# The last block of a vision tower: two tiles of 128 tokens in each step instead of one

## What was changed

The block takes tiles 2u and 2u + 1 together in step u: 13 steps (the last with one tile), written out, with no hardware loop. Buffers are twice as wide and still have two slots. Where an operation has no operand for each tile, one instruction covers both tiles (the residual add, the two float16 splits, the maximum, the gates, the final add, the store); the statistics, the normalization and the exponentials stay one for each tile, with one semaphore signal for the two. The lags shrink from 0 to 7 down to 0 to 5, the order of the stages on each engine changes, and `make_gates` becomes a tensor_tensor with a broadcast operand.

```diff
-    c.gated = sb("gated", [P, 2, P])
+    c.gated = sb("gated", [P, 2, 2, P])
...
+FINAL_STEPS = -(-TILES // 2)
...
-        xb = sb("x_with_bias", [P, 2, DC, P])
-        stats = sb("stats_h", [P, 2, 6])
-        mean_var = sb("mean_var_h", [P, 2, 2])
-        var_eps = sb("var_eps_h", [P, 2])
-        rstd = sb("rstd_h", [P, 2])
-        x3 = sb("x3", [P, 2, D])
...
-        ps_x = psum("ps_x_back", [P, 2, 512])
-        ps_t = psum("ps_x3_t", [P, 2, 512])
-        ps_m = psum("ps_mixed", [P, 2, MIX])
-        ps_g = psum("ps_gated_t", [P, 2, P])
-        ps_b = psum("ps_out", [P, 2, 512])
+        xb = sb("x_with_bias", [P, 2, DC, 2 * P])
+        stats = sb("stats_h", [P, 2, 2, 6])
+        mean_var = sb("mean_var_h", [P, 2, 2, 2])
+        var_eps = sb("var_eps_h", [P, 2, 2])
+        rstd = sb("rstd_h", [P, 2, 2])
+        x3 = sb("x3", [P, 2, 2, D])
...
+        ps_x = psum("ps_x_back", [P, 2, 2, D])
+        ps_t = psum("ps_x3_t", [P, 2, 2, DC, P])
+        ps_m = psum("ps_mixed", [P, 2, 2, MIX])
+        ps_g = psum("ps_gated_t", [P, 2, 2, P])
+        ps_b = psum("ps_out", [P, 2, 2, D])
...
+        def tiles_in(u):
+            return min(2, TILES - 2 * u)
+
+        def all_steps(*stages):
+            deepest = max(lag for lag, _ in stages)
+            for j in range(FINAL_STEPS + deepest):
+                for lag, stage in stages:
+                    if 0 <= j - lag < FINAL_STEPS:
+                        stage(j - lag, (j - lag) % 2, tiles_in(j - lag))
+
...
-            def store(t, s):
-                rows = P if not isinstance(t, int) else min(P, N - t * P)
-                sp.wait_ge(out_made, t + 1)
-                sp.dma_start(d["out"][bass.ds(t * P, rows), :], out_tile[0:rows, s, :]).then_inc(stored[s], 16)
-
-            in_loop(sp, 0, TILES - 1, store)
-            store(TILES - 1, (TILES - 1) % 2)
-            sp.wait_ge(stored[0], 16 * ((TILES + 1) // 2))
-            sp.wait_ge(stored[1], 16 * (TILES // 2))
+            for u in range(FINAL_STEPS):
+                s = u % 2
+                sp.wait_ge(out_made, u + 1)
+                if tiles_in(u) == 2:
+                    rows = d["out"][2 * u * P:2 * (u + 1) * P, :].rearrange("(i p) n -> p i n", p=P)
+                    sp.dma_start(rows, out_tile[:, s, :, :]).then_inc(stored[s], 16)
+                else:
+                    rows = N - 2 * u * P
+                    sp.dma_start(d["out"][2 * u * P:N, :], out_tile[0:rows, s, 0, :]).then_inc(stored[s], 16)
+            sp.wait_ge(stored[0], 16 * ((FINAL_STEPS + 1) // 2))
+            sp.wait_ge(stored[1], 16 * (FINAL_STEPS // 2))
 
         @block.gpsimd
         def _(pool):
-            def inverse_root(t, s):
-                pool.wait_ge(eps_added, t + 1)
-                if later(t):
-                    pool.wait_ge(x3_made, t - 1)
-                pool.tensor_tensor(rstd[:, s:s + 1], var_eps[:, s:s + 1], power[:, :], ALU.pow).then_inc(rstd_made, 1)
-
-            skewed(pool, TILES, (0, inverse_root))
+            def inverse_root(u, s, n):
+                pool.wait_ge(eps_added, u + 1)
+                if u >= 2:
+                    pool.wait_ge(x3_made, u - 1)
+                pool.tensor_tensor(rstd[:, s, 0:n], var_eps[:, s, 0:n], power[:, 0:1].to_broadcast([P, n]), ALU.pow).then_inc(rstd_made, 1)
+
+            all_steps((0, inverse_root))
...
-            skewed(act, TILES, (5, turned_hi), (0, add_bias), (6, gated_to_hi), (5, exp))
+            def turned_hi(u, s, n):
+            def exp(u, s, n):
+                act.wait_ge(top_negated, u + 1)
+                if u >= 2:
+                    act.wait_ge(gates_made, u - 1)
+                for i in range(n):
+                    out = act.activation(exps[:, s, i, :], ps_m[:, s, i, RANK:MIX], ACT.Exp, bias=neg_top[:, s, i:i + 1], scale=1.0 / WS,
+                                         accum_out=sums[:, s, i:i + 1])
+                out.then_inc(exp_made, 1)
+
+            def gated_to_hi(u, s, n):
+                act.wait_ge(gated_turned, u + 1)
+                if u >= 2:
+                    act.wait_ge(summed, u - 1)
+                act.activation(gated_pair[:, s, HI, 0:n, :], ps_g[:, s, 0:n, :], ACT.Copy).then_inc(gated_hi, 1)
+
+            all_steps((0, add_bias), (4, gated_to_hi), (2, turned_hi), (3, exp))
...
-            def add_x(t, s):
-                dve.wait_ge(turned_back, t + 1)
-                h = residual[:, bass.ds(t, 1), :]
-                dve.tensor_tensor(h, h, ps_x[:, s:s + 1, 0:D], ALU.add).then_inc(h_made, 1)
-
-            def norm(t, s):
-                dve.wait_ge(rstd_made, t + 1)
-                if later(t):
-                    dve.wait_ge(turned, t - 1)
-                dve.tensor_scalar(x3[:, s:s + 1, :], residual[:, bass.ds(t, 1), :], mean_var[:, s, 0:1], rstd[:, s:s + 1],
-                                  ALU.subtract, ALU.mult).then_inc(x3_made, 1)
-
-            def turned_lo(t, s):
-                dve.wait_ge(x3_hi, t + 1)
-                dve.tensor_tensor(x3_pair[:, s, LO], ps_t[:, s, 0:D].rearrange("p (c t) -> p c t", c=DC), x3_pair[:, s, HI],
-                                  ALU.subtract).then_inc(x3_split, 1)
-
-            def make_gates(t, s):
-                dve.wait_ge(inv_made, t + 1)
-                if later(t):
-                    dve.wait_ge(gated_made, t - 1)
-                dve.tensor_scalar(gates[:, s, :], exps[:, s, :], inv[:, s:s + 1], None, ALU.mult).then_inc(gates_made, 1)
-            def gated_to_lo(t, s):
-                dve.wait_ge(gated_hi, t + 1)
-                dve.tensor_tensor(gated_pair[:, s, LO, :], ps_g[:, s, :], gated_pair[:, s, HI, :], ALU.subtract).then_inc(gated_split, 1)
-
-            def finish(t, s):
-                dve.wait_ge(summed, t + 1)
-                if later(t):
-                    dve.wait_ge(stored[s], 8 * t - 8 * s)
-                dve.scalar_tensor_tensor(out_tile[:, s:s + 1, :], ps_b[:, s:s + 1, 0:D], 1.0 / WS, residual[:, bass.ds(t, 1), :],
+            def h_of(u, n):
+                return residual[:, 2 * u:2 * u + n, :]
+
+            def add_x(u, s, n):
+                dve.wait_ge(turned_back, u + 1)
+                dve.tensor_tensor(h_of(u, n), h_of(u, n), ps_x[:, s, 0:n, :], ALU.add).then_inc(h_made, 1)
+
+            def norm(u, s, n):
+                dve.wait_ge(rstd_made, u + 1)
+                if u >= 2:
+                    dve.wait_ge(turned, u - 1)
+                for i in range(n):
+                    out = dve.tensor_scalar(x3[:, s, i, :], residual[:, 2 * u + i, :], mean_var[:, s, i, 0:1], rstd[:, s, i:i + 1],
+                                            ALU.subtract, ALU.mult)
+                out.then_inc(x3_made, 1)
+
+            def turned_lo(u, s, n):
+                dve.wait_ge(x3_hi, u + 1)
+                dve.tensor_tensor(x3_pair[:, s, LO, 0:n], ps_t[:, s, 0:n], x3_pair[:, s, HI, 0:n], ALU.subtract).then_inc(x3_split, 1)
+
+            def make_gates(u, s, n):
+                dve.wait_ge(inv_made, u + 1)
+                if u >= 2:
+                    dve.wait_ge(gated_made, u - 1)
+                dve.tensor_tensor(gates[:, s, 0:n, :], exps[:, s, 0:n, :], inv[:, s, 0:n, None].to_broadcast([P, n, GATED]),
+                                  ALU.mult).then_inc(gates_made, 1)
+
+            def finish(u, s, n):
+                dve.wait_ge(summed, u + 1)
+                if u >= 2:
+                    dve.wait_ge(stored[s], 16 * (u // 2))
+                dve.scalar_tensor_tensor(out_tile[:, s, 0:n, :], ps_b[:, s, 0:n, :], 1.0 / WS, h_of(u, n),
                                          ALU.mult, ALU.add).then_inc(out_made, 1)
 
-            skewed(dve, TILES, (6, invert_sum), (4, norm), (6, make_gates), (2, add_x), (6, keep_mid), (5, turned_lo),
-                   (6, gate), (2, h_stats), (7, finish), (5, highest), (2, h_mean_var), (5, negate_top), (2, plus_eps),
-                   (6, gated_to_lo))
+            all_steps((4, invert_sum), (4, keep_mid), (4, make_gates), (2, norm), (4, gate), (5, finish), (3, turned_lo), (1, add_x),
+                      (3, highest), (1, h_stats), (3, negate_top), (4, gated_to_lo), (1, h_mean_var), (1, plus_eps))
...
-            def mix(t, s):
-                pe.wait_ge(x3_split, t + 1)
-                if later(t):
-                    pe.wait_ge(exp_made, t - 1)
-                    pe.wait_ge(mid_made, t - 1)
-                pe.matmul(ps_m[:, s, :], ones[:, :], b_rows[:, D:D + MIX], start=True, stop=False)
-                split_matmuls(pe, ps_m[:, s, :], lambda a, c: x3_pair[:, s, a, c, :], lambda b, c: mix_pair[:, b, c, :], DC,
-                              first_start=False).then_inc(mixed, 1)
-
+            def mix(u, s, n):
+                pe.wait_ge(x3_split, u + 1)
+                if u >= 2:
+                    pe.wait_ge(exp_made, u - 1)
+                    pe.wait_ge(mid_made, u - 1)
+                for i in range(n):
```

(233 more changed lines are left out.)

## What the kernel has to compute

```python
h = h + _L1_attn_ref(_layernorm(h, axis=-1), ...)
h = h + _L1_ffn_ref(_layernorm(h, axis=-1), ...)

def _L1_ffn_ref(x, base_w, base_b, lora_A, lora_B, router_w, router_b):
    E, R, LORA_ALPHA = 8, 8, 16
    SCALING = LORA_ALPHA / R
    result = jnp.einsum('bsd,od->bso', x, base_w) + base_b
    logits = jnp.einsum('bsd,ed->bse', x, router_w) + router_b
    gating = jax.nn.softmax(logits, axis=-1).astype(jnp.bfloat16)
    mid = jnp.einsum('bsd,dr->bsr', x, lora_A)
    lora_out = jnp.einsum('bsr,erd,bse->bsd', mid, lora_B, gating.astype(jnp.float32))
    return result + lora_out * SCALING
```

## Baseline

| | before |
|---|---|
| time, median of 3 | 1958.32 us (1955.38 to 1960.19) |
| time of the profiled execution | 1962.21 us |
| its span in the profile | 1960.4 us |
| last block in the trace (first x_with_bias to the end) | 1875.43 to 1960.4 us |
| VectorE busy from 1905 to 1925 us | 18.07 of 20.00 us |
| TensorE busy in the same stretch, granted clock | 15.09 of 20.00 us, 1.00 |
| TensorE granted clock from 1875.4 to 1885 us | 0.51 |

### Profiler output for the unedited kernel

One profiled execution on the slowest core, in us unless ns is written; L12 is line 12 of the kernel. 1 busy time (PEld: TensorE's weight loads), 2 busy tenths in 40 slices (PEclk: granted clock), 3 DMA queues, 4 the chain that ended last, 5 costly groups with the idle time before them and its releaser, 6 DMA issues. The chain is left out here.

```text
span 1960.4 us, 69664 instructions
## 1 busy us (share of the span) xinstructions
PE 1767.8 (90%) x29661; PEld 1144.6 (58%) x29662; DVE 1201.6 (61%) x2455; ACT 1108.8 (57%) x2012; POOL 1035.6 (53%) x792
## 2 busy tenths in 40 slices
PE   7799978699999912999999999999999999999866
PEld 6566767578888901555555555555555555555444
DVE  6577757445455466566566565665665665656578
ACT  6576644345444323566666666666666666665444
POOL 5333347000000054677777777777777777776511
PEclk9899955799999955999999999999999999999979
DMA  5395022322221132000000000000000000000001
GB/s 178 113 403 204 3 78 89 128 83 102 82 94 69 44 108 63 29 30 3 29 3 30 3 30 26 7 30 3 30 3 30 3 30 3 30 3 3 3 20 47
DMA packets 45607, 111.09 MB, mean 57 GB/s; under 512 B 6606, under 2 KB 23892, under 8 KB 43286
## 3 DMA queue, kind: packets, MB, share of 16 engines
q1 hardware_dynamic: 40596, 94.24, 13.5%
q0 software_dynamic: 4736, 12.85, 1.9%
q10 hardware_dynamic: 4, 0.00, 0.0%
HBM read 58.37 MB, written 48.69 MB: 55 GB/s over the span
## 5 line engine op out<-in xcount | busy, mean ns | idle before, releaser
L1849 PE MATMUL ps_kv<-layer_w_pair,pair 128*128 128x512 f16 x2304 | 545.7, 380 | 0.0
L1779 DVE SCALAR_TENSOR_TENSOR kv<-ps_kv,kv_b 128x512 f32<-128x512 f32 x384 | 265.6, 692 | 379.9 <-PE ps_kv L1849 362.8
L1676 POOL TENSOR_TENSOR kv_pair<-kv,kv_pair 128x1024 f16<-128x1024 f32 x192 | 410.1, 2136 | 135.8 <-ACT kv_pair L1717 135.7
L1849 PEld LDWEIGHTS ps_kv<-layer_w_pair,pair 128*128 128x128 f16 x2304 | 209.3, 97 | 226.8 <-issue 0.5
L1717 ACT ACTIVATE kv_pair<-kv 128x1024 f16<-128x1024 f32 x192 | 201.0, 1047 | 128.4 <-DVE kv L1779 128.4
L1687 POOL TENSOR_TENSOR outer_pair<-outer,outer_pair 128x1024 f16<-128x1024 f32 x96 | 205.0, 2136 | 129.2 <-ACT outer_pair L1747 129.2
L1747 ACT ACTIVATE outer_pair<-outer 128x1024 f16<-128x1024 f32 x96 | 101.5, 1057 | 230.3 <-DVE outer L1798 230.3
L137 PE MATMUL ps_q_or_x<-pair,layer_w_pair 128*128 128x392 f16 x1152 | 213.5, 334 | 7.2 <-PEq L1374 7.2
L137 PE MATMUL ps_q_or_x<-y_pair,layer_w_pair 128*128 128x392 f16 x1152 | 209.8, 332 | 1.2 <-DVE state L1806 1.2
L1414 POOL MEMSET ident_f<- 128x128 f32 x1 | 0.2, 205 | 342.8 <-POOLq L1186 342.8
L137 PEld LDWEIGHTS ps_q_or_x<-pair,layer_w_pair 128*128 128x128 f16 x1152 | 111.1, 96 | 102.5 <-DVE layer_w_pair L1553 7.6
(11 more groups left out here) (271 smaller groups left out, 2924.5 us busy)
## 6 DMA issues: line engine op xcount, KB each, us to landing
queue<-zeros SPq DMA_DIRECT2D x53, 512.0 KB, 5.8
patches<-in_patches_dram SPq DMA_DIRECT2D x25, 384.0 KB, 3.0
layer_w_raw<-in_qkv_w_dram SPq DMA_DIRECT2D x12, 768.0 KB, 4.3
expert_w_raw<-in_in_w_dram SPq DMA_DIRECT2D x8, 1024.0 KB, 4.9
expert_w_raw<-in_out_w_dram SPq DMA_DIRECT2D x8, 1024.0 KB, 7.4
x_tile<-queue SPq DMA_DIRECT2D x28, 256.0 KB, 2.6
answers<-y_tile SPq DMA_DIRECT2D x27, 256.0 KB, 2.1
answers<-zeros SPq DMA_DIRECT2D x8, 512.0 KB, 5.9
```

The costliest lines, as they stand in the source:

```text
L1676: pool.tensor_tensor(kv_pair[:, parity, j, LO], kv[:, j], kv_pair[:, parity, j, HI], ALU.subtract).then_inc(kv_split, 1)
L1779: dve.scalar_tensor_tensor(kv[:, j, p % BATCH, :], ps_kv[:, p % 2, :], 1.0 / WS, kv_b[:, s, :], ALU.mult, ALU.add).then_inc(kv_copied, 1)
L1849: mm = pe.matmul(ps_kv[:, p % 2, :], x, w_qkv[:, b, m, D:3 * D], start=(n == 0), stop=(n == len(terms) - 1))
```

## A guess before measuring

VectorE, busy 18.07 of 20 us, was taken to set the pace. Looped pairs save 6.9 us and written-out pairs 1.7, filling and draining give back 2.6, net 6 less: 1952.3 us, range 1946.5 to 1958.5.

## Timing with the edit

Run time stayed within half a per cent, down by 0.48%.

| | before | after |
|---|---|---|
| median of 10 runs each | 1960.02 us (1954.98 to 1963.15) | 1950.28 us (1948.92 to 1953.70) |
| ratio | | 0.9952, 95% interval 0.9943 to 0.9960 |
| time of the profiled execution | 1962.21 us | 1952.54 us |
| its span | 1960.4 us | 1950.8 us |
| last state add of the layers to the end of the span | 87.71 us | 79.37 us |

The changed kernel is about 0.5% faster. Of the 9.6 us by which the two profiled spans differ, 8.3 lie in the last block (row five of the table, from the last `L1806` add to the end). The other 1.3 us came before it, in code that the change does not touch but for a wider memset.

A forecast was written before the change was run, and what follows sets the result against it.

The forecast's parts named there:

- The loop: In the last block, leaving the hardware loop was to save about 0.48 us for each of eight looped pairs.
- The step of two tiles: In the last block, a step was to take about 5.3 us: 4.5 of VectorE's own work and 0.8 of waits.
- The wait for the power: VectorE's normalization waits for GpSimd's power, done 1.02 us after the epsilon add starts, as the lag shrinks to one step.
- The ramp: Filling and draining the last block, five lags of 5.3 us for seven of 2.84, was to give back 2.6 us.
- The strongest way to a slower kernel: In the last block, shorter lags leave every engine waiting in turn: steps of 6.4 us, about 1966 us; chance 0.12.

## Afterwards

### Why the prediction was right

**The outcome and its main cause.** 1952.3 us was forecast, 6 less than before, with 1946.5 to 1958.5 as the range; 1950.28 us were measured, at a ratio of 0.9952, which stands for about 9 us less. The mechanism was right, and the gain was larger than forecast. The change acts where VectorE sets the pace, and it is faster for two reasons. The hardware loop is gone: the old kernel with only its loop written out gains 3.6 us in the last block (ratio 0.9979). And VectorE covers two tiles with one instruction: the changed kernel with just these passes (a pass is one VectorE instruction) split in two again needs 5.60 us and not 5.18 for two tiles, and has a ratio of 0.9983. Its block is 5.5 us longer, 84.85 against 79.37, of which a fall of TensorE's granted clock to 0.50 in that one execution made some 0.7. Taking two tiles in a step without VectorE's wide passes gained nothing over the block: 84.85 us against 84.12 with one tile in each step, both written out; the first reciprocal came 4.2 us later, and the rest of the block was only 3.4 us shorter.

**The loop.** The prediction took 0.48 us for each of eight looped pairs of tiles, 3.9 us, from the difference between a looped step (3.08 us) and a written-out one (2.84). The price of a step was right: in the old kernel with its loop written out one tile took 2.84 us in the middle of the block too. The count was not: VectorE's loop had 14 steps and not 16 (the trace has 14 looped residual adds and 11 others), which makes 3.4 us. The block gained 3.6.

**The step of two tiles.** It was put at 5.3 us, 4.5 of VectorE's own work and 0.8 of waits. It came out at 5.18, but the parts were off in opposite directions and partly cancelled. With the one named wait filled by other work the step is 4.66 us, so the work and its short gaps are 0.16 more than estimated. One reason is that the prediction priced a wide pass by durations, 692 ns against 828 for two narrower ones, a gain of 0.14 us; from start to start, which sets the pace, 512 columns take 0.60 us and twice 256 take 0.66, a gain of 0.06. The waits cost 0.52 us, and not 0.8: the wait for GpSimd's power was nearly all of them, and the product behind the maximum and the exponentials, which the prediction counted in, held VectorE up only at the two ends of the block.

**The wait for the power.** The prediction read from the kernel before that the power is done 1.02 us after the epsilon add starts, and that a lag of one step in place of two exposes it. The trace shows just that: 0.44 us ahead of the normalization in all the full steps but one (0.16). That it set the step was shown by moving one pass of 0.6 us into it, with nothing else changed: the step went from 5.18 to 4.66 us, the block became 5.4 us shorter, and the ratio went to 0.9927.

**The ramp.** This term was mis-sized. The prediction booked 8.6 us of gain for the steps, with that count of eight pairs, and gave 2.6 us back for filling and draining, so 6 were left. With the measured step and the right counts, seven looped pairs save 0.98 us each and five and a half others 0.50, which is 9.6 us. The block gained 8.3, so by this estimate the ramp cost 1.3 us and not 2.6. The first reciprocal of the block now comes 4.1 us later after the layers' last add, 16.20 against 12.07 us, for the first tiles pass through stages twice as long, with the wait for the power (0.86 and 0.82 us in the first two steps) among them. But from the first reciprocal to the last tile's it is 12.1 us less, 58.00 against 70.14, more than the steps alone account for: that stretch holds the drain as well, where seven thin steps have become five. The tail is 0.3 us shorter.

**The strongest way to a slower kernel.** Steps of 6.4 us, with every engine waiting in turn, did not come: VectorE was busy for 18.10 of 20 us in the middle of the block, as much as before, and TensorE had a granted clock of 1.00 there.

**What stays open.** The ratio stands for about 9 us, the block for 8.3. In the profiled executions the block began at 1872.69 us before and 1871.43 after the change, but at 1867.48 in the old kernel with its last loop written out, although the code ahead of it has the same order and sizes in all three, save for a memset twice as wide in the changed one. So differences of some us ahead of the block come and go between single executions and are not put down to the change. What makes a usual step of two tiles with split passes still 0.08 us shorter than two steps of one tile, with a wait of 0.39 us inside, was not taken apart: it holds half as many waits and signals, and another order of the stages. The gain of the loop is shown with the loop taken out on every engine at once; which engine's loop costs the time was not tested alone.

### What to carry to other kernels

When an engine is busy 90% of the time with passes of 0.15 to 0.4 us, count instructions and not only columns: here covering two tiles with each saved 0.42 us of a 5.60 us step, and leaving the hardware loop another 0.48 us for each pair of tiles. When lags are shortened to pay for wider steps, look for the round trip to another engine that no longer fits between two stages, and put a pass whose inputs are ready into the gap. Here the move of a single stage was worth 5.4 us of the block, and the loop 3.6. To price a merged pass, compare the starts of neighbouring passes and not their durations, which overlap.

### What the runs showed of the hardware

A VectorE pass has a fixed part, and pairing pays it once for two tiles: 416 ns for 256 columns and 679 for 512 differ by 263 ns, which by an estimate leaves some 150 ns of 416 that do not grow with the columns. Passes over one column last that long too: the negation of the maximum takes 151 ns for one tile, and 152 for two. The Trainium skill, "VectorE: DVE Perf Modes", section "The TRN2 errata", says that a fixed cost is paid once for each instruction, and gives (N+151)/0.96 ns for an fp32 add; by that formula 512 columns take 691 ns, an estimate within 2% of the 679 here, where one of the two operands lies in PSUM.

Less of that fixed part shows up from start to start than in the durations. Two neighbouring 256-column passes took 0.74 us together in the kernel with the passes split, and one of 512 took 0.68, so merging them saves 0.06 us and not 0.15.

A looped step cost VectorE more than a written-out one: from the low part of the gated product over the reciprocal to the normalization it took 0.11 us longer in one tile and 0.35 in the next, where a round begins. In the second, the exponentials that the trace names as releaser had ended 0.17 us before the reciprocal started. Which instructions of the loop take that time the trace does not say.

A single late start cost nothing here. In the changed kernel one reciprocal came 0.27 us late, at 1907.71 us; the exponentials that the trace names had ended 0.30 us earlier, and the cause was not studied. The wait for the power then shrank from 0.44 to 0.16 us, and the normalization started 5.18 us after the one before, as in the other steps.
